# GpSimd's pixel copies of the first stage held back until VectorE has rounded a unit

**Profiler page.** One profiled execution on the slowest core, in us unless ns is written; L12 is line 12 of the kernel. 1 busy time (PEld: TensorE's weight loads), 2 busy tenths in 40 slices (PEclk: granted clock), 3 DMA queues, 4 the chain that ended last, 5 costly groups with the idle time before them and its releaser, 6 DMA issues. The chain is left out here.

```text
span 1908.3 us, 45923 instructions
## 1 busy us (share of the span) xinstructions
PE 1663.7 (87%) x13765; PEld 1248.9 (65%) x13766; DVE 1252.2 (66%) x4836; ACT 1074.8 (56%) x2574; POOL 1161.6 (61%) x1108
## 2 busy tenths in 40 slices
PE   4999999994569764699999999999994999999995
PEld 2666666663447543466667667667673899998995
DVE  2899899983743002689999999999864333444442
ACT  2666666652436432466776676676751555555553
POOL 2455655431057885226776776766666587878876
PEclk8999999996569887699999999999997999999998
DMA  8989899942014433311111111111112455555553
GB/s 200 239 209 222 212 225 228 228 99 59 10 40 79 67 53 65 99 32 48 52 54 50 53 53 49 52 56 46 45 40 63 67 72 66 71 66 69 71 69 39
DMA packets 257801, 172.48 MB, mean 90 GB/s; under 512 B 25598, under 2 KB 250656, under 8 KB 257632
## 3 DMA queue, kind: packets, MB, share of 16 engines
q1 hardware_dynamic: 206432, 134.16, 28.7%
q0 software_dynamic: 50112, 35.64, 13.9%
q10 hardware_dynamic: 1088, 0.53, 0.1%
HBM read 117.64 MB, written 52.40 MB: 89 GB/s over the span
## 5 line engine op out<-in xcount | busy, mean ns | idle before, releaser
L2373 POOL DMA_INDIRECT out_dram<-r_yw,r_idx x212 | 330.0, 1557 | 94.1 <-issue 53.9
L2255 POOL DMA_INDIRECT rows_scratch<-routed_row,slot_u x256 | 254.6, 994 | 168.6 <-DVE slot_u L2194 105.6
L2438 ACT ACTIVATE r_hT<-r_p_up,r_b1T 128x256 f32<-128x256 f32 x424 | 191.4, 473 | 122.2 <-PE r_p_up L2413 118.6
L1920 ACT ACTIVATE a_probsT<-a_p_sc 98x392 f32<-98x392 f32 x384 | 170.4, 500 | 113.4 <-PE a_p_sc L1677 72.0
L2401 PEld LDWEIGHTS r_p_y<-w_all,r_hT 128*128 128x128 f32 x1696 | 222.5, 192 | 10.8
L2413 PE MATMUL r_p_up<-r_xgT,r_w1e 128*128 128x256 f32 x848 | 221.0, 384 | 9.1 <-DVE r_w1e L2453 8.5
L2401 PE MATMUL r_p_y<-w_all,r_hT 128*128 x1696 | 223.3, 275 | 0.0
L449 PE MATMUL p_embed<-pix,w_pix 96*128 96x392 f32 x512 | 209.1, 516 | 3.5 <-ACT pix L568 3.5
L718 POOL TENSOR_SCALAR vare<-mv 98x4 f32<-98x4 f32 x64 | 29.9, 468 | 218.5 <-DVE mv L703 199.4
L2413 PEld LDWEIGHTS r_p_up<-r_xgT,r_w1e 128*128 128x128 f32 x848 | 146.2, 192 | 22.1 <-issue 8.0
L2025 DVE TENSOR_REDUCE a_negmax<-a_p_max 98x2 bf16<-98x392 f32 x256 | 132.1, 557 | 33.5 <-PE a_p_max L1642 33.5
(11 more groups left out here) (377 smaller groups left out, 4216.9 us busy)
## 6 DMA issues: line engine op xcount, KB each, us to landing
img<-in_x_dram SPq DMA_DIRECT2D x192, 196.0 KB, 4.3
img<-in_x_dram SPq DMA_DIRECT2D x192, 189.0 KB, 4.5
r_xg<-rows_scratch SPq DMA_DIRECT2D x106, 130.0 KB, 2.3
xn_scratch<-xn SPq DMA_DIRECT2D x32, 196.0 KB
h_scratch<-h SPq DMA_DIRECT2D x32, 196.0 KB
h<-h_scratch SPq DMA_DIRECT2D x32, 196.0 KB
h3b<-h_scratch SPq DMA_DIRECT2D x32, 196.0 KB
out_dram<-h SPq DMA_DIRECT2D x32, 196.0 KB
```

Of the source, the lines that this page charges most:

```text
L1920: act.activation(probsT[:, u % 2, i, :], p_sc[i % 2][:, 0:2 * PAIR], ACT.Exp).then_inc(exped, 1)
L2255: pool.indirect_dma_start(rows_dram, bass.IndirectOffsetOnAxis(ap=slot_u[:, u % ROWS, c, t:t + 1], axis=0), row[:, u % ROWS, c, t, :], Non ...
L2373: pool.indirect_dma_start(acc_dram, bass.IndirectOffsetOnAxis(ap=idx[:, (k - 3) % 4, t:t + 1], axis=0), yw[:, (k - 3) % 4, t, :], None, co ...
L2438: act.activation(hT[:, (k - 1) % 2, f, :], p_up[f][:, 0:G], ACT.Silu, bias=b1T[:, bass.ds(e * FC + f, 1)]).then_inc(act_h, 1)
```

**Old kernel.**

| | before |
|---|---|
| median of 3 runs | 1908.24 us (1907.22 to 1909.59) |
| profiled execution: its own time, span | 1910.1 us, 1908.3 us |
| first stage | about the first 430 us of the span |
| busy in 300 to 350 us: PE, DVE, ACT, POOL | 48.33, 47.17, 33.52, 23.97 us |
| DMA share, granted clock there | 0.96, 1.00 |
| busy in 100 to 150 us: PE, DVE | 46.16, 45.35 us, granted clock 0.93 |

**Computes.**

```python
h = _L0_tok_ref(x, L0_tok_w, L0_tok_b, 16)          # patches @ w.T + b, D = 128
h = h + _L0_attn_ref(_layernorm(h, axis=-1), L0_attn_Wq, L0_attn_Wk, L0_attn_Wv)
...
def _act_quant(x):
    scale = 127.0 / jnp.clip(jnp.max(jnp.abs(x), axis=-1, keepdims=True), EPS)
    return jnp.clip(jnp.round(x * scale), -128.0, 127.0) / scale
# attention of the first layer: bitlinear q, k, v, causal softmax, mix
```

**Patch.** Ahead of the two copies of unit `ahead`, GpSimd now also waits until VectorE has done all 22 steps of the norm and rounding of unit `n - 1 = ahead - 2`. The data and the operations are the same. All that stands behind the copies on GpSimd (constants, the next unit's roots) comes after this wait too.

```diff
                 if live(ahead, 0, UNITS):
                     image_there(pool, ahead, k_ahead)
+                    if live(n, 1, UNITS):
+                        wait(pool, ln_step, n * LN_STEPS)
                     for part in range(2):
                         js = slice(half // 2 + 2 * part, half // 2 + 2 * part + 2)
                         pool.tensor_copy(pix[:, k_ahead % 2, js, :], by_column(k_ahead, js)).then_inc(pix_ready_pool, 1)
```

**Outcome.**

| | before | after |
|---|---|---|
| median | 1907.8 us (1906.8 to 1909.59, 10 runs) | 1923.33 us (1922.0 to 1934.87, 9 runs) |
| profiled execution: its own time, span | 1910.1, 1908.3 us | 1925.31, 1923.5 us |
| busy in 300 to 350 us: PE, DVE, ACT, POOL | 48.33, 47.17, 33.52, 23.97 us | 46.56, 36.72, 31.68, 23.35 us |
| DMA share, granted clock there | 0.96, 1.00 | 0.88, 1.00 |
| VectorE busy in the whole span | 1252.2 us | 1180.5 us |

A forecast was written before the change was run, and what follows sets the result against it. TensorE was taken to bound a first-stage unit, which stays at 12.20 us. Units with extra GpSimd work give back 7.9 us, the selects lose 3.4 us: 4.5 us gained, so 1903.8 us, range 1900.0 to 1909.0.

The forecast's parts named there:

- The image load starts 2.5 us later and has some 7 us to spare, so an ordinary unit stays at 12.20 us: First stage, full pipeline: the load waiting for GpSimd's copies starts about 2.5 us later, some 7 us to spare; units stay 12.20 us.
- Removing VectorE's wait for the two pixel copies gives VectorE 2.1 us and TensorE nothing: Ordinary first-stage units: VectorE's 98x4 multiply and scale lose 2.1 us of waiting; TensorE, which bounds the unit, gains nothing.
- The copies do no harm beside the residual add: First stage: moved copies lie beside maxima and the residual add, which reads PSUM and was expected to keep its 1.13 us.
- The rival that the prediction named: Memset units: GpSimd's copies and memsets hold up the residual add, only the selects' loss stays, about 1911 us; no own chance.
- The units with memsets give back 7.9 us: Units with GpSimd work behind copies: constants' memsets 4.7 us, four units' further memset 2.4 us, groups' constants 0.8 us.
- the 0.8 us of the groups' constants: The one unit with the groups' constants behind GpSimd's copies was to give back 0.8 us.
- The selects cost 3.4 us more: GpSimd's 8.4 us of selects start 3.2 us later, delaying VectorE's root: 3.1 us lost, perhaps 0.3 us more at low clock.

**Why the prediction was wrong.**

The main cause: holding back GpSimd's pixel copies holds back the image load that waits for them, SyncE issues the store of `h` behind that load, and VectorE's residual add then waits for the buffer of `h`. With the change these waits add up to 31.6 us over 22 units (0.3 us before), TensorE's waits for `xn` rise from 5.6 to 21.1 us, and the kernel went from 1907.8 to 1923.33 us. With SyncE issuing the stores ahead of the loads, and all else as changed, the kernel took 0.9978 of the time of the kernel before (1907.03 against 1911.65 us); the same exchange in the kernel before made no difference (0.9992, interval 0.9978 to 1.0006). The next stage started at 548.3 us with the change and at 530.1 us with the stores ahead, so this order of the queue costs the changed kernel about 18 us of its first stage, and takes up all that the change gains elsewhere.

- **The image load starts 2.5 us later and has some 7 us to spare, so an ordinary unit stays at 12.20 us.** This step failed. The load did start 2.5 us later, and no engine waited for it once the pipeline was full, but it isn't the only thing that starts late with it. Its twelve issues take 7.7 us of SyncE's queue (305.09 + 0.61 - 297.97 before), and the store of `h` comes after them. Behind the change the store went out 7.0 to 8.1 us into the unit in 21 of the 22 units with a wait (4.5 us before), the residual add that waited for it started 4.3 to 6.4 us after that, with a median of 5.1 us, so at about 12.2 us, and it had wanted the buffer at about 10.5 us. The thirteen units after the selects took 168.66 us instead of 159.36 us, 0.7 us more each. The prediction had asked when the pixels are read and when the load must be there, and had put the work behind the load in the same queue at nothing.
- **Removing VectorE's wait for the two pixel copies gives VectorE 2.1 us and TensorE nothing.** Right, and 2.2 us by the same rows. The two 98x4 operations fell from 1.08 and 1.43 us to 0.16 and 0.17 us. With the stores ahead of the loads ordinary units took 12.20 us, just as in the kernel before, though VectorE's busy time fell by 72 us over the span (1252.2 to 1180.5 us with the change alone). The profile had shown these operations as busy; they were waiting: the 98x4 scale ended with the second copy (309.45 against 309.42 us in the kernel before), and where memsets stood behind the copies it took 3.81 us and ended with the last memset (117.59 against 117.56 us). The Trainium skill, "SBUF — State Buffer", section "SBUF: two separate sides", says that VectorE and GpSimd share a pair of ports that the first to start holds for its whole instruction while the other blocks, and that VectorE needs it in a two-port mode or, against a GpSimd operation that reads SBUF, with two SBUF inputs. The trace agrees in that the small operations ended when GpSimd's did; in which mode the scale ran, no run here shows.
- **The copies do no harm beside the residual add.** Right, as far as they met. It kept its 1.13 us where its first 0.3 us lay beside the copies (305.40 us, copies 302.76 to 305.72) and where all of it lay beside memsets (121.14 to 122.27 us, memsets 120.93 to 122.69), and took 1.12 us beside the selects. That fits the same section of the Trainium skill, by which a VectorE instruction with at most one SBUF input, outside the two-port modes, does not contend with GpSimd: of its two large inputs one lies in PSUM. The rival that the prediction named, copies and memsets holding up this operation, is therefore refuted, although the time came out even above its 1911 us.
- **The units with memsets give back 7.9 us.** Right in size, but hidden. With the stores ahead of the loads the eleven units from 5 to 16 took 134.20 us instead of 141.29 us, all at 12.20 us, 7.1 us less, and the 0.8 us of the groups' constants came as well (158.61 against 159.36 us for the next thirteen). Part of what came back is TensorE's clock: before, the granted clock was 0.82 over 112 to 127 us and 0.95 over 127 to 141 us, around the long wait and in the unit behind it that took 14.63 us without any extra work on GpSimd (TensorE's first work of a unit, at 121.66 us, came after 2.24 us of idle time and took 1.09 us in place of 0.65 us); with the stores ahead of the loads it was 1.00 in both. In the changed kernel as it stands, new waits used up most of this: 139.87 us.
- **The selects cost 3.4 us more.** Right, a little small: the two units took 31.05 us with the change and 31.78 us with the stores first, against 27.77 us, so 3.3 to 4.0 us. With the stores ahead of the loads these two together give about 4 us gained, and the ratio of 0.9978 is 4.2 us. The match is partly luck: in the profiled executions the next stage started 5.5 us earlier (530.1 against 535.6 us), 1.7 us more than these stretches give, and 2.5 us were lost behind it, and no run shows why.
- **Is it the start of the load, or the place of the copies?** Holding back only the load, by some 2.5 us in the kernel before and with GpSimd's copies left early, gave 1.0074 (1.0057 to 1.0091) and 19.5 us of the same waits. Giving `h` four buffers in the changed kernel, with loads and stores in the changed kernel's order, gave 0.9999 (0.9988 to 1.0009). Both point to the store behind the load, and not to the memory port, the pixels or the traffic. What that second kernel still lacked against the one with the stores ahead (1911.9 against 1907.03 us) may come in part from the stores of `lg`, which go out last: ScalarE waited 2.1 us for them in five units. How much of the difference this makes was not measured by a run of its own.

**What to carry to other kernels.**

When a change makes an engine release a buffer later, follow the release into the queue of the engine that issues the next load, and list everything that this queue issues after it: a wait there holds back work that has nothing to do with the buffer. A store that is ready a full unit earlier should be issued ahead of a load that must wait; here `xn` of a unit was written from 298.27 to 299.38 us, and its store went out at 314.42 us. And small operations with long times tell of a wait worth removing only if their engine sets the pace; here the removed 2.2 us per unit showed a gain only in units where GpSimd's extra work had put VectorE behind.

**What the runs showed of the hardware.**

A store of `h`, issued behind twelve image loads, held back the residual add that waited for it until 4.3 to 6.4 us after its issue, with a median of 5.1 us (22 stores; 315.04 to 319.36 us is one of the shortest). That is somewhat more than an image load needed from issue to landing (a median of 4.1 and 4.4 us), though the store's bytes, 196 KB, are those of one such load, and its issue took 0.45 us. The Trainium skill, "DMA: Bandwidth & Descriptors", section "Queues, rings and completion order", says that on each DMA engine descriptors are consumed in the order of the ring, though a later one may finish its write first; that fits a store that shares the wait of the loads issued ahead of it, but no run here measured the store alone.
